# Expert weights held in SBUF for two expert stages, and another order of the small work in the transformer loop

**Profiler page.** How to read it: one execution, slowest core, us unless ns; L and a number is a source line. 1 busy time by engine, 2 the same in 40 slices (tenths; PEclk the granted TensorE clock), 3 DMA queues, 4 the chain that set the end, 5 groups by cost and what they waited for, 6 DMA issues and landing times. The chain is left out here.

```text
span 3117.5 us, 52757 instructions
## 1 busy us (share of the span) xinstructions
PE 2457.1 (79%) x18627; PEld 2058.2 (66%) x18627; DVE 1568.1 (50%) x3095; ACT 1143.3 (37%) x2211; POOL 522.6 (17%) x818
## 2 busy tenths in 40 slices
PE   6979589769977748875785999999888998964256
PEld 4858589769956634764784777777777777744244
DVE  3636512232236741143444776777776777742355
ACT  2323222112213211122223656665656566624422
POOL 0000022122202100510001111122221122110043
PEclk9989699779978969987897999999999999976678
DMA  4000023124341101730565231334145452112066
GB/s 125 1 7 1 18 89 91 52 93 147 91 99 63 36 28 46 265 105 22 223 260 166 75 106 37 83 97 124 52 134 152 112 142 66 25 45 51 1 225 209
DMA packets 147050, 293.50 MB, mean 94 GB/s; under 512 B 37155, under 2 KB 74057, under 8 KB 143717
## 3 DMA queue, kind: packets, MB, share of 16 engines
q1 hardware_dynamic: 127988, 237.43, 24.8%
q0 software_dynamic: 18800, 52.69, 6.1%
HBM read 488.56 MB, written 65.74 MB: 178 GB/s over the span
## 5 line engine op out<-in xcount | busy, mean ns | idle before, releaser
L2226 PE MATMUL tx_ring<-g_ident,tx_p 128*128 128x128 f32 x2552 | 395.9, 283 | 75.3 <-DVE tx_p_t L2470 35.8
L2226 PEld LDWEIGHTS tx_ring<-g_ident,tx_p 128*128 128x128 f32 x2552 | 287.1, 142 | 178.9 <-DVE tx_p_t L2470 58.6
L2470 DVE COPY tx_p_t<-tx_ring 128x512 f32<-128x512 f32 x464 | 305.7, 684 | 129.6 <-PE tx_ring L2226 126.4
L2463 DVE TENSOR_REDUCE tx_neg_max<-tx_scores 128x1 f32<-128x1354 f32 x232 | 362.0, 1561 | 17.6 <-PE tx_scores L2214 17.6
L2360 ACT ACTIVATE tx_p<-tx_scores,tx_neg_max 128x1354 f32<-128x1354 f32 x232 | 322.8, 1392 | 87.2 <-DVE tx_neg_max L2463 84.7
L2367 ACT ACTIVATE tx_p_t<-tx_ring 128x384 f32<-128x384 f32 x232 | 113.7, 490 | 291.1 <-PE tx_ring L2226 287.3
L2214 PE MATMUL tx_scores<-tx_keys,tx_queries 96*128 96x512 f32 (+1 forms) x696 | 203.2, 401 | 14.9 <-DMA tx_queries<-tx_q_hi 11.2
L2266 PE MATMUL tx_ring<-tx_p_t,tx_values 128*32 128x128 f32 x5104 | 170.7, 295 | 13.2 <-ACT tx_p_t L2367 12.7
L2266 PEld LDWEIGHTS tx_ring<-tx_p_t,tx_values 128*32 128x32 f32 x5104 | 152.9, 119 | 26.7 <-ACT tx_p_t L2367 23.9
L2214 PEld LDWEIGHTS tx_scores<-tx_keys,tx_queries 96*128 96x128 f32 x696 | 115.9, 193 | 25.5 <-issue 14.9
L192 PE MATMUL ln_turned<-g_ident,g_xn 128*128 128x128 f32 x176 | 39.4, 408 | 117.5 <-DVE g_xn L179 117.5
(11 more groups left out here) (957 smaller groups left out, 5278.3 us busy)
## 6 DMA issues: line engine op xcount, KB each, us to landing
tx_keys<-expert_keys SPq DMA_DIRECT2D x696, 169.5 KB
lv1e_w<-in_L_ffn_W SPq DMA_DIRECT2D x232, 256.0 KB
tx_w<-in_L_ffn_W SPq DMA_DIRECT2D x58, 1024.0 KB
lv0e_w<-in_L_ffn_W SPq DMA_DIRECT2D x200, 256.0 KB
tx_values<-expert_values SPq DMA_DIRECT2D x58, 704.0 KB
tx_rows<-in_L_ffn_rows SPq DMA_DIRECT2D x29, 640.0 KB, 3.7
sro_we<-_L_ffn_expert_out_weight SPq DMA_DIRECT2D x29, 512.0 KB, 5.6
nee_w<-in_L_ffn_w SPq DMA_DIRECT2D x58, 256.0 KB, 4.3
```

The costliest lines, as they stand in the source:

```text
L2226: last = nc.tensor.transpose(ring[u % 2][:, (t - t0) * P:(t - t0 + 1) * P], p[n % 2][:, t * P:(t + 1) * P], g.ident[:])
L2463: nc.vector.tensor_reduce(neg_max[:, n % 4:n % 4 + 1], sc[n % 2][:, 0:N], AX_X, ALU.max, negate=True)\
L2470: nc.vector.tensor_copy(p_t[:, n % TURNED, t0:t0 + nt, :], ring[u % 2][:, 0:nt * P].rearrange("p (t q) -> p t q", q=P))\
```

**Old kernel.**

| stretch, us | what runs | PE busy | DVE busy | POOL busy | DMA share | GB/s |
|---|---|---|---|---|---|---|
| whole span | | 79% | 50% | 17% | | 94 |
| 1250 to 1300 | `sro` tiles | 46.06 us | 8.94 us | 21.66 us | 0.70 | 240 |
| 1300 to 1350 | `sro` tiles | 41.25 us | 7.75 us | 28.82 us | 0.74 | 252 |
| 2200 to 2250 | `tx` tiles | 45.68 us | 34.64 us | 9.57 us | 0.17 | 44 |
| 2900 to 2950 | end of the graph part, norm | 6.05 us | 23.39 us | 0.00 us | 0.00 | 0 |
| 3000 to 3050 | `nee` tiles | 37.12 us | 29.58 us | 28.09 us | 0.98 | 322 |
| 3050 to 3100 | `nee` tiles, end | 33.52 us | 26.44 us | 21.23 us | 0.66 | 212 |

**Reference program.**

```python
# layer 1: shared hidden plus 8 routed experts, two of them for a row
flat = layernorm(x) * ln_scale + ln_bias
out_shared = swiglu(flat @ shared_in_w.T) @ shared_out_w.T + shared_out_b
h_expert = swiglu(flat @ expert_in_w.T)                      # 512 wide, one for all experts
routed = cnt @ expert_out_bias
for e in range(8):
    routed = routed + comb[:, e:e+1] * (h_expert @ expert_out_weight[e].T)

# layer 2: 8 transformer experts over all rows, two taken for a row
q, k, v = split(x @ Wqkv.T + bqkv)                           # 8 heads of 32
x = layernorm(x + softmax(q @ k.T / sqrt(32)) @ v @ Wo.T + bo)
out = layernorm(x + gelu(gelu(x @ W1.T + bf1) @ W2.T + bf2))  # W1: 256 x 1024

# layer 3: 8 experts, two taken for a row
h = relu(xf @ W1[e] + b1[e])                                 # 256 x 256
y = layernorm(h @ W2[e] + b2[e]) * gamma[e] + beta[e]
out = gate_w0 * y_sel0 + gate_w1 * y_sel1
```

**Change tried.** For layer 1 and layer 3 the weights of all 8 experts, with gates, biases and the other weights of these parts, are loaded once, at the start of the norm that opens the part, and stay in SBUF. The stages then pick an expert by a register that each engine loads from `plan.owner`. In `nee` ScalarE copies the first weight of each tile's expert to a fixed place (`w1_now`). In the transformer loop the same operations stand in another order: the turned rows ahead of the output product, the bias scaling a head later, the end statistics and norm a head earlier, the inverse of the second half in head 6, and the last Gelu between the two hidden halves.

```diff
-def stage_route(nc, g, tag, src_t, gate, width, rule, weights, mask, bias=None, keys=None):
...
-        w = s.sb("w", [P, KD, width])
+        w, w_loaded, bias_all = held or (s.sb("w", [P, KD, width]), s.sem("w_loaded"), None)
...
-            sync.dma_start(w[:], gate.rearrange("(k p) e -> p k e", p=P)).then_inc(w_loaded, 16)
-            if bias is not None:
-                sync.dma_start(bias_all[:], bias.partition_broadcast(P)).then_inc(w_loaded, 16)
+            if held is None:
+                sync.dma_start(w[:], gate.rearrange("(k p) e -> p k e", p=P)).then_inc(w_loaded, 16)
...
-def stage_gated_hidden(nc, g, tag, src_t, shared_dram, expert_dram, h):
+def stage_gated_hidden(nc, g, tag, src_t, held, h):
...
-        w = [s.sb(f"w{i}", [P, KD, 2 * HID]) for i in range(2)]
+        w, w_loaded = held.w_in, held.w_in_loaded
...
-            for i, dram in enumerate((shared_dram, expert_dram)):
-                sync.dma_start(w[i][:], dram.rearrange("(k p) o -> p k o", p=P)).then_inc(w_loaded[i], 16)
...
-def stage_routed_tiles(nc, g, tag, h, shared_dram, expert_dram, plan, bias_dram):
+def stage_routed_tiles(nc, g, tag, h, held, plan, bias_dram):
...
-        ws, we = s.sb("ws", [P, HT, D]), s.sb("we", [P, ROUTED_SETS, HT, D])
+        ws, we, ws_loaded, we_loaded = held.ws, held.we, held.ws_loaded, held.we_loaded
...
-            def load(i):
-                k = i % ROUTED_SETS
-                new = dict(cond=expert(i) != expert(i - ROUTED_SETS)) if i >= ROUTED_SETS else {}
-                sync.dma_start(we[:, k, :, :].rearrange("p k o -> p (k o)"),
-                               expert_dram[bass.ds(expert(i), 1)].rearrange("o p n -> p (o n)"), **new).then_inc(we_loaded[k], 16)
-
-            sync.dma_start(ws[:], shared_dram.rearrange("(k p) o -> p k o", p=P)).then_inc(ws_loaded, 16)
-            for i in range(ROUTED_SETS):
-                load(i)
             back.load_table(sync)
-            for i in range(ROUTED_SETS, tiles):
-                sync.wait_ge(done, i - ROUTED_SETS + 1)
-                load(i)
             back.load(sync, sent, all_sent)
...
+            of = owners(nc.tensor, plan)
+
...
             def project(i):
                 pe.wait_ge(turned_read, i + 1)
-                pe.wait_ge(we_loaded[i % ROUTED_SETS], 16 * (i // ROUTED_SETS + 1))
+                if i == 0:
+                    pe.wait_ge(we_loaded, 16 * plan.experts)
                 if i >= 2:
                     pe.wait_ge(y_done, i - 1)
                 for f in range(HT):
-                    last = nc.tensor.matmul(row[i % 2][:, 0:D], hg_t[:, i % 2, f, :], we[:, i % ROUTED_SETS, f, :],
+                    last = nc.tensor.matmul(row[i % 2][:, 0:D], hg_t[:, i % 2, f, :], we[:, of(i), f, :].rearrange("p o n -> p (o n)"),
                                             start=(f == 0), stop=(f == HT - 1))
                 last.then_inc(done, 1)
...
+class RoutedWeights:
...
+    def load(self, sync):
+        a = self.a
+        sync.dma_start(self.affine[:], a["L1_ffn_affine"]).then_inc(self.affine_loaded, 16)
+        sync.dma_start(self.gates[:], a["L1_ffn_gates"].rearrange("(k p) e -> p k e", p=P)).then_inc(self.gates_loaded, 16)
+        sync.dma_start(self.gate_bias[:], a["L1_ffn_gate_bias"].partition_broadcast(P)).then_inc(self.gates_loaded, 16)
+        for i, name in enumerate(("L1_ffn_shared_in_w", "L1_ffn_expert_in_w")):
+            sync.dma_start(self.w_in[i][:], a[name].rearrange("(k p) o -> p k o", p=P)).then_inc(self.w_in_loaded[i], 16)
+        sync.dma_start(self.ws[:], a["L1_ffn_shared_out_w"].rearrange("(k p) o -> p k o", p=P)).then_inc(self.ws_loaded, 16)
+        for e in range(self.experts):
+            sync.dma_start(self.we[:, e, :, :].rearrange("p k o -> p (k o)"), a["L1_ffn_expert_out_weight"][e])\
+                .then_inc(self.we_loaded, 16)
...
                 @block.sync
                 def _(sync):
-                    sync.dma_start(affine[:], a["L1_ffn_affine"]).then_inc(loaded, 16)
-                    sync.wait_ge(loaded, 16)
+                    sync.wait_ge(held.affine_loaded, 16)
...
+def owners(eng, plan):
+
+    held = {}
+
+    def of(i):
+        if i not in held:
+            held[i] = eng.value_load(plan.owner[0:1, i:i + 1], min_val=0, max_val=plan.experts - 1)
+        return bass.ds(held[i], 1)
+    return of
+
...
-PE_EXTRAS = {0: ("inverse1", "values1"), 1: ("output", "turn_rows"), 2: ("queries",), 3: ("turn_middle",), 4: ("inverse0", "values0"),
+PE_EXTRAS = {0: ("inverse1", "values1"), 1: ("turn_rows", "output"), 2: ("queries",), 3: ("turn_middle",), 4: ("inverse0", "values0"),
...
                     if hd == 1:
+                        if i + 1 < tiles:
+                            turn_rows(i + 1)
                         if i:
                             output(i - 1)
-                        if i + 1 < tiles:
-                            turn_rows(i + 1)
...
                     if hd == 1:
+                        if i + 1 < tiles:
+                            keep_rows(i + 1)
                         if 0 < i <= tiles:
                             keep_output(i - 1)
-                        if i + 1 < tiles:
-                            keep_rows(i + 1)
...
                     if hd == 5:
                         if 0 < i <= tiles:
                             hidden(i - 1, 0)
-                            hidden(i - 1, 1)
                         if i >= 2:
                             result(i - 2)
+                        if 0 < i <= tiles:
+                            hidden(i - 1, 1)
...
-                    if hd == 0:
+                    if hd == 0 and 0 < i <= tiles:
+                        context(i - 1, 1)
+                    if hd == 1:
                         if i + 1 < tiles:
                             scale_bias(i + 1)
                         if 0 < i <= tiles:
-                            context(i - 1, 1)
-                    if hd == 1 and 0 < i <= tiles:
-                        middle_stats(i - 1)
...
+                    if hd == 5 and i >= 2:
+                        end_stats(i - 2)
                     if hd == 6:
                         if i >= 2:
-                            end_stats(i - 2)
+                            end_norm(i - 2)
                         if 0 < i <= tiles:
                             add_second(i - 1)
-                    if hd == 7:
-                        if i >= 2:
-                            end_norm(i - 2)
                         if i < tiles:
                             inverse(i, 1)
...
+class NormedWeights:
...
+        sync.dma_start(self.gate[:], a["L3_ffn_Wg"].rearrange("(k p) e -> p k e", p=P)).then_inc(self.gate_loaded, 16)
+        for e in range(self.experts):
+            sync.dma_start(self.w1[:, e, :, :].rearrange("p k o -> p (k o)"), a["L3_ffn_w"][e, :, 0:KD * D])\
+                .then_inc(self.w_loaded, 16)
+            sync.dma_start(self.w2[:, e, :, :].rearrange("p k o -> p (k o)"), a["L3_ffn_w"][e, :, KD * D:2 * KD * D])\
+                .then_inc(self.w_loaded, 16)
+            sync.dma_start(self.b1[:, e, :], a["L3_ffn_cols"][e]).then_inc(self.small_loaded, 16)
+            sync.dma_start(self.rows[:, e, :, :].rearrange("p r d -> p (r d)"),
+                           a["L3_ffn_rows"][e:e + 1].rearrange("o r d -> o (r d)").to_broadcast([P, 2 * D]))\
+                .then_inc(self.small_loaded, 16)
...
+        w1_now = s.sb("w1_now", [P, 2, KD, D])
...
-            for i in range(SETS):
-                load(i)
             back.load_table(sync)
-            for i in range(SETS, tiles):
-                sync.wait_ge(second_done, i - SETS + 1)
-                sync.wait_ge(out_done, i - SETS + 1)
-                load(i)
             back.load(sync, sent, all_sent)
...
             def first(i):
                 pe.wait_ge(turned_read, i + 1)
-                pe.wait_ge(w_loaded[i % SETS], 32 * (i // SETS + 1))
+                pe.wait_ge(brought, i + 1)
                 if i >= 2:
                     pe.wait_ge(h_done, i - 1)
                 for f in range(ht):
                     for k in range(KD):
-                        last = nc.tensor.matmul(wide[i % 2][:, f * P:(f + 1) * P], w1[:, i % SETS, k, f * P:(f + 1) * P],
+                        last = nc.tensor.matmul(wide[i % 2][:, f * P:(f + 1) * P], w1_now[:, i % 2, k, f * P:(f + 1) * P],
                                                 xg_t[:, i % 2, k, :], start=(k == 0), stop=(k == KD - 1))
                 last.then_inc(first_done, 1)
 
...
+            def bring(i):
+                if i == 0:
+                    act.wait_ge(w_loaded, 32 * experts)
+                if i >= 2:
+                    act.wait_ge(first_done, i - 1)
+                nc.scalar.activation(w1_now[:, i % 2, :, :].rearrange("p k o -> p (k o)"),
+                                     w1[:, of(i), :, :].rearrange("p e k o -> p (e k o)"), ACT.Copy).then_inc(brought, 1)
...
+            bring(0)
+            bring(1)
             keep_rows(0)
```

(89 more changed lines are left out.)

21 lines of the change are left out of this document (6 added, 15 removed).

**After the run.** The kernel now needs 1.6% less time.

The kernel after took 3069.87 us (median of 4 runs, 3062.15 to 3071.32) against 3118.48 us for the kernel before (4 runs, 3117.1 to 3120.5): a ratio of 0.9839, interval 0.9821 to 0.9856, or 48.6 us less. Its profiled execution took 3070.76 us, with a span of 3069.0 us.

The account below looks back on a forecast made before the run. It took weight waits, GpSimd's issues with PE, DMA in the normed stage, and loop waits between PE and VectorE as limits. Savings of 24 + 8.5 + 16 - 4 + 34, about 78 us, gave 3040 us, between 3012 and 3072.

Parts of the forecast that it names:

- the four terms of its sum: Savings of 24 us at layer 1's start, 8.5 in routed tiles, 16 less 4 in the normed part, 34 in the transformer loop.
- The two waits for weights in layer 1: Routed stage: PE's 9.0 us for the hidden and 11.0 us for the shared output weight vanish, about 20 us.
- The routed tiles: Routed stage: tiles go from about 3.2 us to some 2.9, set by GpSimd's indirect issues and PE, giving 8 to 9 us.
- The last part, the normed stage and its norm: Normed stage, bound by DMA before: 8 us from the start and 8 from the tiles, less 4 for loading early.
- The 8 us at the start: Normed stage: loads of constants (5.42 and 3.96 us) and a send (4.66 us) stand on its chain; 8 us gained from the start.
- The charge for loading early: Norm ahead of the normed stage: some thirty more SyncE issues, charged at 4 us.
- The transformer loop: New order moves VectorE's column wait and PE's wait for VectorE into VectorE's idle time: 1.2 us per tile over 28 tiles, 34 us.
- PE's wait of 1.2 us a tile for VectorE: Transformer loop: PE waits 33.1 us in 27 times behind the end norm and last head's inverse; the new order should remove it.
- VectorE's wait of 1.9 us a tile for the small columns: Transformer loop: VectorE waits 48.6 us in 25 times for the columns; the new order should move this into its idle time.
- The way to be slower: Register loads stall PE and VectorE over 1 us each in 58 tiles; 100 us lost against 40 gained, about 3180 us; slower 0.03.

**Why the prediction was right in direction and range, and wrong in its parts.**

The forecast was 3040 us, between 3012 and 3072; the kernel took 3069.87 us, 48.6 us less than before where 78 were forecast. The direction is right, but the time lies only 2 us inside the slow edge of the range: three of the four terms of its sum were too high (24, 12 and 34 us for 14, 3.4 and 20.5), and the fourth came near its number by errors that cancel.

**The main cause of the measured gain.** It has two parts. By marks in the two traces about 23 us came from the routed stage of layer 1 and the steps ahead of it, where weights are now in SBUF when they are needed, and 20.5 us from the new order in the transformer loop. Held weights in the last part gave only 3.4 us. Whole times divide it nearly so: the kernel before with the new order alone took 3090.27 us against 3117.32, 27 us less, and held weights took it from there to 3069.87, 20 us less. Five of the 27 us lie ahead of the loop, where the two programs are the same, and so are no gain of the order. In the loop one move was needed for all of the gain: with VectorE's end norm and inverse alone put back into the last head the kernel took 3091.00 us, 21 us more.

**The two waits for weights in layer 1, counted as 20 us, gave about 9.** PE stood 9.0 and 11.0 us with a weight's DMA as the releaser. With the weights held it still stands 4.0 and 7.0 us. A wait that begins with a block holds the change of block too, and the trace names only what came last. With the affine and gate loads, the gate product and the plan ahead of them, that part of layer 1 gave 14 us by the marks of the two traces, where 24 were forecast. This term was mis-sized.

**The routed tiles, counted as 8 to 9 us, gave 9.4**, but from other lengths than the forecast had. It took a tile at 3.2 us before and saw 2.9 after, set by GpSimd's two indirect issues and PE. The tile took 2.79 us before, less already than the forecast's end, and 2.42 after. Both were some 0.4 us too long, so that the difference came out right is luck. What sets the tile was named rightly in GpSimd: 22 of its 29 sends waited for VectorE's results before and 6 after, and for most of the stage a send and a fetch take it 2.57 us, back to back. With constant experts in place of register loads the routed results took 67.6 us against 67.8, so the loads on PE cost nothing there.

**The last part, the normed stage and its norm, counted as 16 us less 4, gave 3.4.** That DMA bound the tiles was right: its share fell from 0.98 to 0.27. The tile went from 3.12 us only to 2.90, where 2.8 was forecast, which is 6 us. The 8 us at the start did not come: the first tile's rows are fetched only once the plan is made, and the first result came 7.9 us behind the first turned rows, before it was 8.5. What holds the tile at 2.90 is in part the new work: with constant experts it went to 2.53 us, so that choosing the expert by a register costs 10.3 us in 28 tiles. The charge for loading early, 4 us, was nearly right: it cost 2.9. SyncE issues 33 DMAs there, most of them 0.47 to 0.48 us apart. The first and the last line of its queue, after:

```profile
2890.59 0.37 SPq L2702 DMA_DIRECT2D new_gate<-in_L_ffn_Wg  x1
...
2906.11 0.43 SPq L2709 DMA_DIRECT2D new_rows<-in_L_ffn_rows  x1
```

The last of the other engines, ScalarE, is done at 2902.1, and the gate product starts at 2907.0: the block could not end before SyncE's last issue.

**The transformer loop, counted as 34 us, gave 20.5, and by another way.** The forecast took PE's wait of 1.2 us a tile for VectorE as time that each tile would lose. Two steps of it failed. Taking the wait away shortened a tile by only 0.7 us. And the new order was taken as a whole, as if none of its moves cost anything: the turned rows ahead of the output product cost 0.6 us a tile. So the undisturbed tile went from 36.65 us only to 36.55. With the output product put first again the tile takes 35.93 us and the kernel 3051.50 us, 18.4 us less than with the change as made. With the rows first the output product comes later, and its result reaches VectorE later: VectorE waited 24.0 us in 27 times for it (2.8 us in 17 before), with the statistics of the middle norm standing ahead of the drains of head 2, for which PE then waits 0.45 us. In the kernel with the output first that wait of VectorE is not listed.

Most of the loop's gain came from the clock, which the forecast did not speak of. In the kernel before, PE idled 1.29 us ahead of the last transposes of head 0 in each of 26 tiles. In 12 of them the value product behind it ran 4.00 to 4.28 us in place of 2.61, in one of them with the granted clock at 0.61, most of it at 1.2 GHz, and the tile took 38.0 to 38.3 us in place of 36.65. These drops cost 18.8 us. Counted by moves over 28 tiles, the early inverse gives 20 us, the rows ahead of the output product take 17 back, and some 17 come from the drops and other disturbed tiles that are gone (23.0 us above the undisturbed tile before, 6.2 after); together that is about the 20.5. Every kernel with the early norm and inverse, whose gap there is about 0.3 us, is without regular drops, also the one with the old way of loading weights. Both kernels with the gap of 1.29 us have them: the kernel before in about every second tile, the one with only norm and inverse put back, whose tiles are 0.6 us longer, in one of five. So the gap goes with the drops, but what decides in which tile one comes stays open. The Trainium skill, page "TensorE: Matmul & The Clock Gate", section "A second HAM failure mode: psum-queue depth-cycling", tells of a matmul kernel whose clock swings between the two levels because PE idles briefly between groups as it cycles through its PSUM banks. This trace agrees for its longest gap: behind 1.29 us of idle time a tile often lost about 1.6 us more. Gaps of 0.2 to 0.5 us, of which each tile after has nine, came without drops.

**VectorE's wait of 1.9 us a tile for the small columns** was counted as a part of the price. With the scaling of the bias back in its old place the kernel took 3066.11 us, against 3069.87 with it moved, so that move gave nothing. The wait had shrunk there to 4.9 us in 5 times, because the early end norm frees the buffer and so lets the columns be asked for earlier. What it cost at its old size no run shows.

**The way to be slower**, over a microsecond for each register load, did not come. The loads cost 0.37 us a tile in the normed stage and nothing in the routed one.

**What to carry to other kernels.**

Where a change moves several small steps of a tight loop, price and try each move by itself: here one gave 0.7 us a tile and another took 0.6 back, and the sum hid both. Compare single iterations of a loop, not only its sum, and look at the granted clock in the long ones: here it told tiles that lost the clock from tiles whose order was slower. And when a weight is held to end a wait at the start of a block, take off what the change of block costs anyway. When an index in a register takes the place of a load, it costs where an engine reads it just ahead of its step on the path.

**What the runs showed of the hardware.**

- A gap of 1.29 us in a loop where PE is busy some 33 of 37 us went with drops of the granted clock to half, in 12 of 26 tiles of 36.65 us and in 5 of 25 tiles of 37.26 us. One drop cost about 1.6 us.
- Register loads for the expert, one a tile on PE, ScalarE and VectorE, cost 0.37 us a tile in the normed stage. With them PE stood 8.1 us in 21 times ahead of its first product with issue as the releaser, without them 0.8 us in 4 times. In the routed stage, where GpSimd set the pace, the one on PE cost nothing.
- In the norm ahead of the normed stage SyncE issued DMAs of 1 KB and of 256 KB alike, most of them 0.47 to 0.48 us apart; with 33 of them in one block, the issues set the end of a block in which all other engines were done sooner.
- GpSimd's indirect DMAs take it 0.98 us each with 0.3 us between them. 29 sends and the 21 fetches that are not made ahead are 64 of the 67.8 us between the first and the last routed result.
- In one tile of the loop after, in one of the new order alone and in one of the kernel with the bias scaling moved back, PE stood 3.17, 2.6 and 3.7 us in head 1 with issue as the releaser. Their tiles took 41.28, 39.32 and 41.88 us. Nothing in these runs shows why.
